# Turning one-hot marks with transposing DMAs in the first typed layer of a graph network

### What does this kernel compute?

```python
def hgt_layer(x, src, dst, ntype, etype, Wk, Wq, Wv, Wa, W_att, W_msg, pri, skip):
    k = typed_linear(x, ntype, Wk).reshape(n, H, DH)
    q = typed_linear(x, ntype, Wq).reshape(n, H, DH)
    v = typed_linear(x, ntype, Wv).reshape(n, H, DH)
    kw = edge_typed(k[src], etype, W_att)
    mv = edge_typed(v[src], etype, W_msg)
    a = (kw * q[dst]).sum(-1) * pri.T[etype] / np.sqrt(DH)
    mx = segment_max(a, dst, num_segments=n)
    ex = jnp.exp(a - mx[dst])
    den = segment_sum(ex, dst, num_segments=n)
    att = ex / den[dst]
    agg = segment_sum(att[:, :, None] * mv, dst, num_segments=n)
    h_a = typed_linear(agg.reshape(n, H * DH), ntype, Wa)
    sk = sigmoid(skip)[ntype][:, None]
    return h_a * sk + x * (1.0 - sk)
for l in range(L):                       # L = 2
    ho = hgt_layer(x, src, dst, ntype, etype, Wk[l], Wq[l], Wv[l], ...)
    x = layer_norm(x + ho, ln_g[l], ln_b[l])
```

### What does the change do?

In the first typed layer SyncE issues one transposing DMA for each step of a quad, from `oh` in SBUF to `oht` in SBUF. The transposes on TensorE, their PSUM buffer, the copy on ScalarE and their semaphores are gone. The write of a quad's `oht` to DRAM stands behind the transposes of the next quad in SyncE's order. TensorE waits for the DMAs of the quad, and VectorE for them before it writes over old marks. The scratch tile `left` now lies in the unused `shift` constant.

```diff
-            left = p.sb("left", [P, 1, D])
+            left = g.shift[:, 0:D].rearrange("p (a d) -> p a d", a=1)
...
-        turned_oh = p.ps("turned_oh", [P, WIDEST * P], BF16)
...
+        steps_turned = lambda q: 16 * sum(QUAD_STEPS[c][1] for c in range(q, QUADS, 2))
...
@@ tensor
-                def turn(q):
-                    start, n = QUAD_STEPS[q]
-                    pe.wait_ge(marked, place(q) + 1)
-                    wait(pe, copied, place(q))
-                    for k in range(n):
-                        mm = t_.transpose(turned_oh[:, k * P:(k + 1) * P], oh[:, OH_AT[q] + k, :], g.ident_bf[:])
-                    mm.then_inc(flipped, 1)
...
-                if tables:
-                    turn(QUADS - 1)
...
-                                    pe.wait_ge(copied, n + 1)
+                                    pe.wait_ge(oht_in[n % 2], steps_turned(q))
...
-                        if tables and j == 0 and q > 0:
-                            turn(q - 1)
...
@@ vector
-                        dve.wait_ge(flipped, place(OH_OLD[q]) + 1)
                         for old in OH_OVER[q]:
+                            dve.wait_ge(oht_in[place(old) % 2], steps_turned(old))
                             dve.wait_ge(oh_sent[place(old) % 4], 16 * (place(old) // 4 + 1))
...
@@ scalar
-                def keep_turned(q):
-                    n = QUAD_STEPS[q][1]
-                    act.wait_ge(flipped, place(q) + 1)
-                    wait(act, expanded, place(q) - 1)
-                    wait(act, oht_sent[place(q) % 2], 16 * (place(q) // 2))
-                    s.copy(oht[:, place(q) % 2, 0:n * P], turned_oh[:, 0:n * P]).then_inc(copied, 1)
...
@@ sync
+                def keep_turned(q):
+                    of, n = place(q) % 2, QUAD_STEPS[q][1]
+                    sp.wait_ge(oht_in[of], steps_turned(q))
+                    sp.dma_start(g.by_node_marks[q, :, 0:n * P], oht[:, of, 0:n * P]).then_inc(oht_sent[of], 16)
+
...
                         sp.dma_start(g.by_edge_marks[q, :, 0:n * P], marks).then_inc(oh_sent[seq % 4], 16)
-                        sp.wait_ge(copied, seq + 1)
-                        sp.dma_start(g.by_node_marks[q, :, 0:n * P], sheet).then_inc(oht_sent[seq % 2], 16)
+                        wait(sp, expanded, seq - 1)
+                        wait(sp, oht_sent[seq % 2], 16 * (seq // 2))
+                        for k in range(n):
+                            sp.dma_start(oht[:, seq % 2, k * P:(k + 1) * P], oh[:, OH_AT[q] + k, :], transpose=True)\
+                                .then_inc(oht_in[seq % 2], 16)
+                        if seq:
+                            keep_turned(q + 1)
+                        if q == 0:
+                            keep_turned(0)
```

More of the change, by code:

```diff
@@ L1956, in stream_layer @@
         gathered = [p.sem(f"gathered{s}") for s in range(SLOTS)]
-        marked, flipped, copied, expanded, scored, summed = (
-            p.sem(n) for n in ("marked", "flipped", "copied", "expanded", "scored", "summed"))
+        marked, expanded, scored, summed = (p.sem(n) for n in ("marked", "expanded", "scored", "summed"))
         turned_s, ended, picked, carried, returned, lowered, raised, turned_p, kept_p, weighed, heated, added = (
@@ L2326, in _ @@
                 act.wait_ge(chain, 2)
[L2327 to L2335, removed]
+                for u in range(last_slot + 1):
                     side(u)
```

### What does the profiler show before the change?

One profiled execution on the slowest core, in us unless ns is written; L12 is line 12 of the kernel. 1 busy time (PEld: TensorE's weight loads), 2 busy tenths in 40 slices (PEclk: granted clock), 3 DMA queues, 4 the chain that ended last, 5 costly groups with the idle time before them and its releaser, 6 DMA issues. The chain is left out here.

```text
span 2985.4 us, 43711 instructions
## 1 busy us (share of the span) xinstructions
PE 1817.9 (61%) x14461; PEld 1499.5 (50%) x14462; DVE 1674.0 (56%) x4303; ACT 783.1 (26%) x1807; POOL 1532.2 (51%) x1569
## 2 busy tenths in 40 slices
PE   1297878888775778775458056666645443331587
PEld 0276767777674667664411035555544433320587
DVE  6654666777673677775455857777764111110464
ACT  2132565654431444331136000000000000000122
POOL 0002774655672777777200037777774777777100
PEclk9998899988885788787679565555656555555799
DMA  2034654555552565555267036665653333221443
GB/s 102 17 158 165 189 185 168 170 180 163 165 153 88 175 194 180 175 168 157 74 220 212 23 109 192 195 189 182 200 162 120 96 97 92 86 80 60 147 165 106
DMA packets 204230, 429.69 MB, mean 144 GB/s; under 512 B 41342, under 2 KB 122963, under 8 KB 200179
## 3 DMA queue, kind: packets, MB, share of 16 engines
q1 hardware_dynamic: 132900, 245.57, 24.6%
q0 software_dynamic: 62560, 154.65, 18.2%
q10 hardware_dynamic: 8560, 26.81, 2.3%
HBM read 291.50 MB, written 135.37 MB: 143 GB/s over the span
## 5 line engine op out<-in xcount | busy, mean ns | idle before, releaser
L1981 POOL DMA_INDIRECT stream_ring<-rel_tab,rel_idx x391 | 403.1, 1031 | 488.7 <-POOLq L279 273.9
L2461 POOL DMA_INDIRECT attend_ring<-q_tab,src_idx x391 | 370.4, 947 | 433.2 <-POOLq L279 314.4
L1981 POOL DMA_INDIRECT stream_ring<-next_tab,rel_idx x391 | 384.1, 982 | 169.5 <-issue 115.4
L2776 POOL DMA_INDIRECT messages<-spread_values_ring,pos x391 | 374.4, 957 | 148.1 <-issue 118.0
L2002 PE MATMUL stream_near_rows<-q_parts_window,stream_oht 128*128 128x128 bf16 x3294 | 327.2, 243 | 46.4 <-DVE layer_weights L2124 32.2
L2741 PE MATMUL spread_values_value_rows<-v_parts_w,spread_values_oht 128*128 128x128 bf16 x1647 | 175.0, 293 | 269.4 <-DVE spread_values_ring L2755 259.6
L2002 PEld LDWEIGHTS stream_near_rows<-q_parts_window,stream_oht 128*128 128x128 bf16 x3294 | 265.0, 111 | 77.8 <-issue 52.0
L2741 PEld LDWEIGHTS spread_values_value_rows<-v_parts_w,spread_values_oht 128*128 128x128 bf16 x1647 | 154.0, 135 | 290.2 <-issue 279.0
L2755 DVE TENSOR_TENSOR spread_values_ring<-spread_values_value_rows,probs_w 128x512 f32<-128x512 f32 (+1 forms) x98 | 67.7, 691 | 391.7 <-DMA messages<-spread_values_ring,pos 380.1
L2509 PE MATMUL attend_near_rows<-q_parts_window,attend_oht 128*128 128x128 bf16 x1647 | 200.1, 290 | 49.8 <-DVE layer_weights L2585 38.9
L2040 PE MATMUL stream_sums<-stream_ring,layer_weights 128*128 128x132 f32 x1152 | 198.6, 322 | 13.1 <-DVE stream_ring L2175 10.3
(11 more groups left out here) (340 smaller groups left out, 3784.8 us busy)
## 6 DMA issues: line engine op xcount, KB each, us to landing
messages<-layer_weights SPq DMA_DIRECT2D x51, 550.0 KB
finish_msgs<-messages SPq DMA_DIRECT2D x25, 1122.0 KB
place_w_ea<-edge_attr SPq DMA_DIRECT2D x56, 448.0 KB
rel_tab<-tab_tab SPq DMA_DIRECT2D x25, 768.0 KB
next_tab<-layer_weights ACTq DMA_DIRECT2D x25, 768.0 KB
stream_ring<-rel_tab,rel_idx POOLq DMA_INDIRECT x391
stream_ring<-next_tab,rel_idx POOLq DMA_INDIRECT x391
attend_ring<-q_tab,src_idx POOLq DMA_INDIRECT x391
```

The lines of the kernel that those rows point to most:

```text
L1981: nc.gpsimd.indirect_dma_start(out=ring[:, at_ring(t), 0:2 * D], out_offset=None, in_=tab_in, in_offset=bass.IndirectOffsetOnAxis(ap=g.rel ...
L2461: nc.gpsimd.indirect_dma_start(out=ring[:, at_ring(t), :], out_offset=None, in_=g.q_tab, in_offset=bass.IndirectOffsetOnAxis(ap=g.src_idx[ ...
L2776: nc.gpsimd.indirect_dma_start(out=g.messages, out_offset=bass.IndirectOffsetOnAxis(ap=g.pos[:, t:t + 1], axis=0), in_=ring[:, slot, t % Q ...
```

### How fast was the old version?

| what | us |
|---|---|
| time, median of 3 runs | 2988.89 (2987.89 to 2989.09) |
| the profiled execution, its own time | 2987.17 |
| the profiled execution, span of the trace | 2985.4 |
| busy in the span: TensorE matmul, VectorE, ScalarE, GpSimd | 1817.9, 1674.0, 783.1, 1532.2 |
| first typed layer, first to last write of the transposed marks | 275.9 to 894.0 |

### What was predicted before the run?

The prediction took TensorE as the fullest engine of the first typed layer, with SyncE's issues fitting beside it. It took 35 us of the 53.6 us of transposes off 2988.9 us, giving 2954 us, range 2920 to 3130 us.

### Did it help?

Change in run time: +11.7%.

| what | before | after |
|---|---|---|
| time, median (lowest to highest), us | 2988.39 (2987.68 to 2989.09) | 3337.49 (3334.75 to 3340.77) |
| span of the profiled execution, us | 2985.4 | 3333.0 |
| first typed layer, first filling of `oht` (copy or transposing DMA) to last write of the marks, us | 275.4 to 894.0 | 275.3 to 1248.6 |
| second typed layer, first to last load of the marks, us | 942.4 to 1432.4 | 1294.2 to 1783.9 |

The kernel became 11.7% slower: the ratio to before is 1.1169, with a 95% interval of 1.1149 to 1.1188. As far as the profile tells, all of it is in the stretch that was changed. The first typed layer grew from 618.6 to 973.3 us (+354.7), the second is as long as it was (490.0 and 489.7 us), and the whole span grew by 347.6 us. No other stretch became longer; together they are 7 us shorter.

The account below looks back on a forecast made before the run.

Parts of the forecast that it names:

- TensorE is the fullest engine, and the transposes on it count: First typed layer: TensorE busy 82% from 430 to 895 us; removing 53.6 us of transposes gives back 35 us.
- The price of a transposing issue: SyncE, first typed layer: a transposing issue costs double the plain 0.32 us; 4.2 us a quad fits in 6.3 us.
- break-even of 1.0 us: SyncE, first typed layer: the price of one transposing issue, near 1.0 us, at which the change stops paying.
- The 5 us that two sheets hide: First typed layer: a quad's transposes run while TensorE expands the quad before, hiding about 5 us of issue and landing.
- The way to the other side: First typed layer: 1.2 us transposing issues make SyncE the bound, 722 for 618 us, about 3093 us; slower overall had 0.44.
- DMA engines full: First typed layer: 70,272 packets add 40% to a 52% DMA share, transposes land late, TensorE waits; no chance of its own.

### Why was the prediction wrong?

**The main cause.** The change replaces 549 transposes on TensorE by 549 transposing DMAs that SyncE issues one after the other, and each holds SyncE for 1.31 us, the short pause to the next one included (722 us in all). With the two writes of each quad (97 us), the wait for the write of the sheet (122 us) and small gaps, SyncE needs 974 us for a layer that took 618.6 us before. With plain DMAs of the same size, count and waits, which leave the marks unturned, the kernel took 3050.4 us in place of 3337.5; with one plain DMA for each quad it took 2963.4 us. Halving the data of each transposing DMA changed neither its issue (median 1.23 us) nor the kernel (3332.5 us). The cost of 349.1 us thus splits into 287.1 us for the transposing kind of issue and 87.0 us for 549 DMAs in place of 98, less the 25.0 us by which this last kernel lay under the 2988.4 us of before (25.8 us against the kernel before as timed beside it).

**TensorE is the fullest engine, and the transposes on it count.** This was right in direction. The prediction took 35 us for the 53.6 us of transposes. With one plain DMA for each quad the kernel gained 25.8 us on before, and by its interval 21 to 33 us. TensorE still waited 30.8 us for copies in that kernel, so what the transposes alone would give back was not isolated; 35 us is neither shown nor far off.

**The price of a transposing issue. This is the step that failed.** The prediction found no row of a transposing DMA, took twice the 0.32 us of a plain issue without a reason for the factor, and got 4.2 us a quad, which would fit in the 6.3 us of a quad. A transpose took SyncE 1.31 us, never under 1.09 us: four times the plain issue, and above the break-even of 1.0 us that the prediction itself had worked out. With its writes and waits SyncE needed 9.9 us a quad. Even the plain price was too low. The 0.32 us belonged to single writes from SBUF to DRAM; plain copies from SBUF to SBUF took 0.67 us in unbroken runs, and 0.47 us when one was issued for a whole quad.

**The 5 us that two sheets hide.** The prediction let two sheets hide about 5 us of issue and landing. That was argued for one quad's latency, and it works only while SyncE has slack. It had none: it waited 4.1 us in the whole layer for TensorE to free a sheet. A second buffer can hide the delay of one quad; it doesn't shorten the 9.9 us that SyncE needs for each.

**The way to the other side.** SyncE as the bound was named as the strongest rival, at 3093 us, from 1.2 us for a transpose and 0.32 us for each write, 722 us in all. Transposes at 1.31 us (+63 us), writes at 0.50 us (+34 us), and what was left out, 122 us of waits for the write that SyncE had just issued and 33 us of gaps, make the 974 us. The mechanism of this rival was right, but its sum held issues only, and that is why the measured time lay beyond even the range's upper end of 3130 us. The wait was readable in the diff: the write of a quad's sheet is issued at the end of one round, and the next round waits for it before its transposes. With that write issued after the second transpose of the quad, the kernel took 3260.2 us, 77.3 us less. The prediction's break-even of 1.0 us was too high for the same reason: with 97, 122 and 33 us taken from the 618 us of the layer, 366 us are left for 549 transposes, by this estimate 0.67 us each.

**DMA engines full.** The prediction's second rival was that the transfers fill the DMA engines and the sheets come late. It fell. Transposing DMAs brought 87,937 packets more to the queue than it had before (116,064 less 28,127). At the old 56 ns each they would have filled another 50% of the 16 engines over the old layer. The prediction had 70,272 packets and 40%; it was 160 packets for each DMA and not 128. The queue's busy time rose from 16.0% of 16 x 620 us to 19.6% of 16 x 975 us, that is by 1,470 us or 17 ns for each new packet. The share of the DMA engines fell to 0.47, where it had been 0.51 to 0.54. With half of the data in each transposing DMA, and 35,136 packets fewer, the kernel took 3332.5 us, as good as the same. Nor did the transposes land late: where TensorE waited, it started 1.4 us (median) after a quad's last issue, against 2.0 us with plain DMAs.

**Fewer DMAs, or a second engine that issues them.** The Trainium skill, "DMA: Bandwidth & Descriptors", Rules for kernel authors, advises to coalesce many small transfers. The runs agree: the same bytes in 98 DMAs rather than 549 were 87.0 us faster, although the row length of each DMA changed with their count. The same section of the Trainium skill says that to spread DMAs over several engines only saves the issue time of their sequencers. Here that issue time is the bound, so it might be worth having. But the Trainium skill, same page, section DMA Transpose (X-bar), warns that transposes of two streams in flight together can silently corrupt each other's results. No run here shows this, and no kernel that splits the transposes over SyncE and ScalarE was tried.

**What stays open.** Why 549 plain DMAs were 61 us slower than before and 98 were 26 us faster is shown as a sum only. Issues in runs at 0.67 us, more landings for each quad, and rows of 256 bytes rather than whole quads changed together. The traces speak for the issues, but don't show it: from the first to the end of the last issue of a quad's copies passed 3.5 us (median) with 549 DMAs and 0.47 us with 98, while TensorE, where it waited, started no later after the last issue (2.0 us against 3.0 us). No run separates the three. The order of SyncE's waits has little part in it: with the write issued earlier, the kernel of 549 plain DMAs took 3041.7 us in place of 3050.4, 8.7 us less, with intervals that just overlap.

### What carries over to other kernels?

Before work is moved to DMAs, count the instructions that issue them and price the engine that issues them as one more engine with a budget for each round: here 5.6 transposes x 1.31 us are 7.3 us in a round that had 6.3 us. For a transposing DMA the price was the same for 64x128 and for 128x128 bf16, so here it went by the instruction and not by the data; larger ones were not tried. TensorE and ScalarE did the same work in 53.6 and 74.0 us. Add to that engine's sum the waits that its program order makes, above all one for a write that it issued just before.

### What was not expected of the hardware?

- A transposing DMA of 128x128 bf16, SBUF to SBUF, held SyncE for 1.09 to 2.71 us, median 1.23, mean 1.28 (1.31 with the pause to the next one), and moving 64 of the 128 rows changes nothing (1.09 to 2.50, median 1.23).
- Single plain writes of SyncE, SBUF to DRAM, took 0.32 us in the kernel before. Plain copies of 32 KB, SBUF to SBUF, took 0.67 us on average in unbroken runs, and never under 0.465 us. One copy for a whole quad, of 96 to 256 KB, took 0.47 us (median). What the difference is made of was not isolated.
- Data of a transposing DMA was there soon after: TensorE started 1.16 us after the last issue of one quad's five, and 1.1 to 3.4 us after it over all quads for which it waited.
- With 549 fewer matmuls TensorE's busy time over the whole span rose, from 1817.9 to 1857.9 us, and its granted clock fell in the changed layer: from 0.95, 0.89 and 0.84 of full speed in the windows from 430 to 895 us down to 0.81, 0.77 and 0.79, where the engine was less busy. The 3,294 matmuls that pick q took 258 ns each in place of 243. The Trainium skill, "TensorE: Matmul & The Clock Gate", What's actually happening, has 1.2 and 2.4 GHz as the clock's only levels. Read so, 0.81 would be a mix with 62% of the window at the higher one, by an estimate. In this case the engine that was made to wait also became slower at what was left.
